# Attention output carried to the output projection by way of DRAM in place of transposes on TensorE

**Profile.** How to read it: one execution, slowest core, us unless ns; L and a number is a source line. 1 busy time by engine, 2 the same in 40 slices (tenths; PEclk the granted TensorE clock), 3 DMA queues, 4 the chain that set the end, 5 groups by cost and what they waited for, 6 DMA issues and landing times.

```text
span 1240.2 us, 23615 instructions
## 1 busy us (share of the span) xinstructions
PE 1141.1 (92%) x7461; PEld 499.8 (40%) x7461; DVE 1011.2 (82%) x3194; ACT 912.5 (74%) x2134; POOL 420.2 (34%) x631
## 2 busy tenths in 40 slices
PE   4499999999999999999999999999999999987664
PEld 2123433444345434543354334543454335334442
DVE  5688779888988888888888888888888888952898
ACT  3137767788777877687778777777868776876797
POOL 2013432235223521433223522252244321223586
PEclk9669989999999999999999999999999999999676
DMA  3832460305130333006020613033300611000123
GB/s 100 170 53 70 149 130 6 48 2 100 43 53 2 65 79 53 2 11 132 19 36 2 110 33 53 2 73 70 53 2 22 122 31 25 2 2 1 35 103 135
DMA packets 45818, 68.23 MB, mean 55 GB/s; under 512 B 10240, under 2 KB 27392, under 8 KB 45696
## 3 DMA queue, kind: packets, MB, share of 16 engines
q1 hardware_dynamic: 45696, 66.74, 25.6%
HBM read 41.81 MB, written 24.12 MB: 53 GB/s over the span
## 4 chain that ended last, share of the span: by engine, by line
PE 77%; POOL 6%; issue 5%; DVE 5%; ACT 4%; DMA 2%; SPq 1%; ACTq 0%; POOLq 0%; DVEq 0%
PE ps_o L622 22%; PE ps_t L604 19%; PE ps_m L590 19%; PE ps_m L575 4%; PE ps_m L547 4%; POOL qkv L1245 3%; PE ps_m L542 2%; PE ps_m L562 2%; ACT prob L792 2%; DVE masked L976 1%; PE ps_m L536 1%; POOL z_rstd L1195 1%; DVE maxes L980 1%; PE ps_m L569 1%; DMA qst<-max_rows 1%
## 5 line engine op out<-in xcount | busy, mean ns | idle before, releaser
L792 ACT ACTIVATE prob<-ps_t 128x512 f32<-128x512 f32 (+3 forms) x1536 | 685.2, 496 | 240.1 <-PE ps_t L604 236.4
L976 DVE CUSTOM_DVE_ANT_0 masked<-ps_m,causal 128x128 bf16<-128x128 f32 (+3 forms) x1024 | 445.9, 486 | 75.2 <-PE ps_m L590 70.0
L604 PE MATMUL ps_t<-qst,kst 99*128 99x512 bf16 (+3 forms) x1536 | 479.4, 330 | 5.6 <-DMA qst<-max_rows 3.7
L590 PE MATMUL ps_m<-kst,qst 96*128 96x512 bf16 (+3 forms) x1536 | 449.3, 336 | 21.9 <-DMA qst<-scratch 15.6
L980 DVE TENSOR_REDUCE maxes<-ps_m 128x1 f32<-128x512 f32 x512 | 331.0, 685 | 50.9 <-PE ps_m L590 47.0
L1210 POOL TENSOR_SCALAR_AFFINE_SELECT prob<-prob 128x512 f32<-128x512 f32 x256 | 162.6, 635 | 576.5 <-ACT prob L792 576.5
L622 PE MATMUL ps_o<-prob,vst 128*32 128x512 f32 (+3 forms) x3072 | 329.3, 501 | 4.2 <-ACT o_sb L801 2.7
L590 PEld LDWEIGHTS ps_m<-kst,qst 96*128 96x128 bf16 x1536 | 140.8, 99 | 276.6 <-issue 88.4
L604 PEld LDWEIGHTS ps_t<-qst,kst 99*128 99x128 bf16 x1536 | 147.7, 98 | 186.4 <-ACT prob L792 109.3
L622 PEld LDWEIGHTS ps_o<-prob,vst 128*32 128x32 f32 x3072 | 61.7, 108 | 129.0 <-issue 87.3
L976 DVE DVE_READ_ACCUMULATOR2_ANT maxes<- 128x1 f32 x1024 | 84.6, 83 | 0.0
(11 more groups left out here) (117 smaller groups left out, 888.6 us busy)
## 6 DMA issues: line engine op xcount, KB each, us to landing
qst<-scratch SPq DMA_DIRECT2D x192, 128.0 KB, 5.3
scratch<-parts SPq DMA_DIRECT2D x15, 768.0 KB, 6.0
rows<-in_L_attn_x_dram SPq DMA_DIRECT2D x8, 1024.0 KB, 8.5
kst<-scratch SPq DMA_DIRECT2D x48, 128.0 KB, 4.2
out_dram<-prob SPq DMA_DIRECT2D x8, 512.0 KB, 2.9
scratch<-parts SPq DMA_DIRECT2D x10, 384.0 KB, 3.9
out_dram<-s_sb SPq DMA_DIRECT2D x4, 512.0 KB, 2.9
out_dram<-resid SPq DMA_DIRECT2D x4, 512.0 KB, 2.9
```

The source lines that it names most:

```text
L590: last = pe.matmul(ring[:, n * length:(n + 1) * length], qst[u // 2][0:KROWS, NKV * (u % 2) + j, qt * P:(qt + 1) * P], kst[par][0:KROWS, j ...
L604: pe.matmul(ps_t[:, i % RING, q0:CHUNK], kst[par][:, head, kt * P:(kt + 1) * P], qst[u // 2][:, NKV * (u % 2) + head, c * CHUNK + q0:(c + ...
L792: act.activation(prob[:, n % 3, head, q0:CHUNK], ps_t[:, i % RING, q0:CHUNK], ACT.Exp, scale=DH ** -0.5).then_inc(exped, 1)
L976: last = dve.tensor_tensor_reduce(masked[:, i % 2, m * length:(m + 1) * length], view[:, m, :], causal[:, CHUNK - length:CHUNK], 1.0, NEG, ...
```

**Timings so far.**

| | us |
|---|---|
| median of 3 runs | 1239.49 (1237.39 to 1241.19) |
| the profiled execution's own time | 1242.46 |
| its span | 1240.2 |
| busy PE / DVE / ACT / POOL | 1141.1 / 1011.2 / 912.5 / 420.2 |
| share of the span | 92% / 82% / 74% / 34% |

**Reference program.**

```python
def _L0_attn_ref(x, w_q, w_k, w_v, w_o, norm_w):       # x: (8, 1024, 256); 16 heads of 16, 4 KV heads
    xn = x * jax.lax.rsqrt(jnp.mean(x * x, axis=-1, keepdims=True) + EPS) * norm_w
    q = (xn @ w_q).reshape(b, n, N_HEADS, D_HEAD).transpose(0, 2, 1, 3)
    k = (xn @ w_k).reshape(b, n, KV_HEADS, D_HEAD).transpose(0, 2, 1, 3)
    v = (xn @ w_v).reshape(b, n, KV_HEADS, D_HEAD).transpose(0, 2, 1, 3)
    ...
    scores = jnp.einsum('brknd,bkmd->brknm', q5, k) / scale      # q, k with rotary factors
    scores = jnp.where(causal, scores, jnp.float32(-jnp.inf))
    p = jax.nn.softmax(scores, axis=-1)
    s = jnp.einsum('brknm,bkmd->brknd', p, v)
    s = s.reshape(b, N_HEADS, n, D_HEAD).transpose(0, 2, 1, 3).reshape(b, n, d)
    return x + s @ w_o
...
    x = _layernorm(x + _L0_attn_ref(x, ...), axis=-1)
    x = _layernorm(x + _L0_ffn_ref(x, ...), axis=-1)    # int8 product with one scale for all of x
```

**Change tried.** Each half of a unit's output is copied to one of two o_sb buffers and stored to DRAM with its denominators. For each of four quarters of a batch (half of the heads, half of the queries) the denominators are fetched as 128x32, inverted on VectorE, stored again, and fetched broadcast over the 16 rows of each head, while the outputs are fetched straight into the layout with head columns on the partitions. GpSimd multiplies the two, and the projection reads sT, which is now as wide as the batch. The second unit's query stack is loaded apart from the first's, on the same queue, after other transfers. The last quarter of the last batch takes its last four heads by transposes, and its other four by a fetch and a reciprocal of their own. The "out" and "sT" jobs are gone.

```diff
-OUT_HEAD, JOB_HEAD, SIDE_HEAD = 2, 0, 2
+READ_HEAD, JOB_HEAD, SIDE_HEAD = 2, 0, 2
...
 
 STEP_ROOM = 384
-PE_ROOM = {"xT": 60, "kv": 180, "q": 180, "vT": 60, "out": 60, "sT": 60, "wo": 180}
-DVE_ROOM = {"kv": 160, "q": 160, "out": 160, "wo": 400}
+PE_ROOM = {"xT": 60, "kv": 180, "q": 180, "vT": 60, "wo": 180}
+DVE_ROOM = {"kv": 160, "q": 160, "wo": 400}
 
 
 MAX_STEP = 8
-OUT_STEPS = 2, 6
-ST_STEPS = 3, 5, 9, 11
-WO_STEPS = 4, 7, 10, 12
+WO_STEPS = 4, 6, 12, 14
 XT_STEPS = 13, 15, 16, 17
 KV_STEPS = 19, 21
...
 RESULT_LAG = 6
-SUMSQ_STEP = 3
-RMS_STEP = 7
-SCALE_STEPS = [8, 9, 14, 16]
+SUMSQ_STEP = 1
+RMS_STEP = 5
+SCALE_STEPS = [9, 11, 14, 16]
+INVERT_STEPS = [22, 34, 45, 5]
+JOIN_STEPS = [31, 40, 1, 10]
 PART_STEPS = [22, 23, 24, 25, 27, 30]
 
...
         prob = sb("prob", [P, 3, NKV, CHUNK])
+        w8_bf = prob[:, 1, 0].bitcast(BF16)[:, 0:HALVES * DM].rearrange("p (h n) -> p h n", h=HALVES)
         w8_sb = prob[:, 0].bitcast(I32).rearrange("p (h n) w -> p h (n w)", h=HALVES)
-        o_sb = sb("o_sb", [P, CHUNK])
-        denom_inv = sb("denom_inv", [P, 4, NKV])
-        s_sb = sb("s_sb", [P, TILES, DM])
-        sT = sb("sT", [P, HALVES, 2 * P])
+        o_sb = sb("o_sb", [P, 2, CHUNK])
+        denoms = sb("denoms", [P, 8 * CHUNK // P])
+        denom_inv = sb("denom_inv", [P, CHUNK])
+        sT = sb("sT", [P, HALVES, SEQ])
...
@@ -440,9 +443,56 @@
             def load_k(b, par):
                 load_stack(kst[par], 0, slice(0, NKV), K_ORDER, b, k_in)
 
-            def load_q(half, b):
-                for j, heads in enumerate((slice(0, NKV), slice(NKV, 8))):
-                    load_stack(qst[half], 1 + half, heads, Q_ORDER, b, q_in[2 * half + j])
+            def load_q(u, b):
+                half, j = divmod(u, 2)
+                load_stack(qst[half], 1 + half, slice(NKV * j, NKV * (j + 1)), Q_ORDER, b, q_in[u])
+
+            def store_output(i, b):
+
+                u, c = divmod(i, 2)
+                sp.wait_ge(o_read, b * 8 + i + 1)
+                sp.dma_start(outputs[b % 2, u, :, c * CHUNK:(c + 1) * CHUNK], o_sb[:, i % 2]).then_inc(o_stored[i % 2], 16)
+
+            def heads_of(k, b):
+
+                h, c = divmod(k, 2)
+                return outputs[b % 2, 2 * h:2 * h + 2, :, c * CHUNK:(c + 1) * CHUNK].rearrange("u (j d) n -> (u j) d n", d=VW)
+
+            def fetch_denoms(k, b):
+
+                h, c = divmod(k, 2)
+                sp.wait_ge(o_stored[c], b * 64 + 32 * h + 32)
+                if b or k:
+                    sp.wait_ge(inverse_out, 16 * (b * 4 + k))
+                sp.dma_start(denoms[:, :], heads_of(k, b)[:, DH].rearrange("a (g w) -> a g w", g=16)).then_inc(denoms_in, 16)
+
+            def store_inverse(k, b):
+
+                sp.wait_ge(inverted, b * 4 + k + 1)
+                if b or k:
+                    sp.wait_ge(s_in, 32 * (b * 4 + k))
+                sp.dma_start(inverses.rearrange("a (g w) -> (a g) w", g=16), denoms[:, :]).then_inc(inverse_out, 16)
+
+            def fetch_outputs(k, b):
+
+                h, c = divmod(k, 2)
+                cols = slice(c * CHUNK, (c + 1) * CHUNK)
+                sp.wait_ge(o_stored[c], b * 64 + 32 * h + 32)
+                if b:
+                    sp.wait_ge(full["wo"], b * 4 - 2 + 2 * c)
+                if b or k:
+                    sp.wait_ge(joined, b * 4 + k)
+                sp.dma_start(sT[:, h, cols], heads_of(k, b)[:, 0:DH]).then_inc(s_in, 16)
+                sp.wait_ge(inverse_out, 16 * (b * 4 + k) + 16)
+                sp.dma_start(denom_inv[:, :], inverses.unsqueeze(1).broadcast_to([8, DH, CHUNK])).then_inc(s_in, 16)
+
+            def fetch_half(b):
+
+                sp.wait_ge(o_stored[1], b * 64 + 48)
+                sp.wait_ge(full["wo"], b * 4)
+                heads = heads_of(3, b)[0:NKV]
+                sp.dma_start(sT[0:64, 1, CHUNK:SEQ], heads[:, 0:DH]).then_inc(half_in, 16)
+                sp.dma_start(half_inv, heads[:, DH:DH + 1].broadcast_to([NKV, DH, CHUNK])).then_inc(half_in, 16)
 
...
+                load_q(2, b)
+                if not first:
+                    store_output(7, b - 1)
+                load_q(3, b)
+                if not first:
+                    fetch_denoms(3, b - 1)
+                if first:
+                    load_x(range(2, NB // 2), x_in)
+                store_output(0, b)
+                if not first:
+                    store_inverse(3, b - 1)
+                    fetch_outputs(3, b - 1)
                 load_max(1, b)
                 if first:
-                    load_x(range(2, NB // 2), x_in)
+                    load_x(range(NB // 2, NB), x_in)
+                store_output(1, b)
+                store_output(2, b)
+                fetch_denoms(0, b)
                 load_max(2, b)
-                if first:
-                    load_x(range(NB // 2, NB), x_in)
+                store_inverse(0, b)
                 if not last:
                     store_parts(0, b + 1)
+                store_output(3, b)
+                if not last:
                     load_k(b + 1, 1 - par)
                     store_parts(1, b + 1)
-
                     wait_apart(sp, pv_done, b * STEPS + 2 * UNIT_STEPS)
                     load_q(0, b + 1)
+                fetch_outputs(0, b)
+                store_output(4, b)
+                fetch_denoms(1, b)
                 load_max(3, b)
+                store_inverse(1, b)
+                fetch_outputs(1, b)
                 if not last:
                     store_parts(2, b + 1)
+                    load_q(1, b + 1)
+                store_output(5, b)
+                if last:
+                    fetch_half(b)
+                store_output(6, b)
+                fetch_denoms(2, b)
+                if not last:
                     load_max(0, b + 1)
+                store_inverse(2, b)
+                fetch_outputs(2, b)
 
             every_batch(sp, batch)
 
@@ -520,7 +598,7 @@
                     else:
...
-                elif kind == "out":
-
-                    pe.wait_ge(o_read, b * 8 + i + 1)
-                    for t in range(4):
-                        last = pe.transpose(bank_[:, t * P:(t + 1) * P], o_sb[:, t * P:(t + 1) * P], ident[:, :])
-                elif kind == "sT":
-
-
-                    wait_read(pe, "out", 6 if isinstance(b, int) and b == NB - 1 and i < 2 else 7, b)
-                    for h in range(HALVES):
-                        for t in range(2):
-                            last = pe.transpose(bank_[:, (2 * h + t) * P:(2 * h + t + 1) * P],
-                                                s_sb[:, 2 * i + t, h * P:(h + 1) * P], ident[:, :])
                 elif kind == "wo":
-                    wait_read(pe, "sT", i, b)
+
+                    pe.wait_ge(joined, b * 4 + 3 + i // 2)
                     for t in range(2):
+                        at = (2 * i + t) * P
                         for h in range(HALVES):
-                            last = pe.matmul(bank_[:, t * DM:(t + 1) * DM], (xnT[:, h, i * 2 * P:] if tail else sT[:, h])[:, t * P:(t + 1) * P],
+                            last = pe.matmul(bank_[:, t * DM:(t + 1) * DM], sT[:, h, at:at + P],
                                              w_o_sb[:, h], start=h == 0, stop=h == HALVES - 1)
                 last.then_inc(full[kind], 1)
 
...
-            job("out", 7, b, 1, None, ring_bank("out", b, 7))
             pe.wait_ge(bank_read, NB * UNITS * NMB)
+            pe.wait_ge(o_read, NB * 8)
+            for t in range(4):
+                last = pe.transpose(banks_a[0][:, t * P:(t + 1) * P], o_sb[:, 1, t * P:(t + 1) * P], ident[:, :])
+            last.then_inc(last_full, 1)
+            for i in (0, 1):
+                job("wo", i, b, 1, None, banks_b[i])
+            pe.wait_ge(last_normal, 1)
+            for t in range(4):
+                last = pe.transpose(banks_a[1][:, t * P:(t + 1) * P], last_s[:, t], ident[:, :])
+            last.then_inc(last_full, 1)
+            pe.wait_ge(last_read, 1)
             for i in (2, 3):
-                job("sT", i, b, 1, None, banks_a[i])
-            for i in (2, 3):
-                job("wo", i, b, 1, None, banks_b[i - 2], True)
+                job("wo", i, b, 1, None, banks_b[i])
 
             pe.wait_ge(amax_done, NB + 1)
             pe.transpose(banks_a[0][:, 0:P], amax_row[:, :].to_broadcast([P, P]), ident[:, :]).then_inc(amax_spread, 1)
...
                 act.wait_ge(pv_done, b * STEPS + u * UNIT_STEPS + (4, UNIT_STEPS)[c])
-                if not (isinstance(b, int) and b == 0 and i == 0):
-                    act.wait_ge(full["out"], b * 8 + i)
-                act.activation(o_sb[:, :], ps_o[:, :], ACT.Copy).then_inc(o_read, 1)
+                n = b * 4 + i // 2
+                if n:
+                    act.wait_ge(o_stored[c], 16 * n)
+                act.activation(o_sb[:, i % 2], ps_o[:, :], ACT.Copy).then_inc(o_read, 1)
...
             b = NB - 1
             read_output(b, 7)
-            for i in (2, 3):
```

(126 more changed lines are left out.)

**Predicted.** TensorE was taken to bound the kernel, busy 396 of 400 us from 300 to 700 us. The sum was 1239.5 - 57 + 10 + 6 = 1198 us, shaded to 1196, with a range of 1176 to 1222 us.

**Outcome.** The edit cost 2.0% of the run time.

The changed kernel takes 1265.38 us (median of 4 runs, 1260.84 to 1275.49) against 1240.34 us for the kernel before in the same session. The ratio is 1.020, with a 95% interval of 1.017 to 1.024: slower by 2%, where 1196 us were forecast. The profiled execution (1275.49 us, span 1273.8 us) is the slowest of the four, 10 us above their median, so that losses read from its trace are on the large side.

The account below looks back on a forecast made before the run.

Parts of the forecast that it names:

- TensorE time that goes away should shorten the span nearly one for one.: Steady part, 300 to 700 us: with TensorE idle only 4 us, removed TensorE time was to come off the span.
- GpSimd has been busy a third of the time ... the round trips have several steps of room.: Batches: lightly used GpSimd and DMA engines, with steps of about 2.7 us, were to leave the round trips several steps.
- under 0.3: Steady part, 300 to 700 us: the busy share of the DMA engines, given as a reason that round trips have room.
- The count of the added work: Batches: 32 reciprocals of 128x32 on VectorE and 28 multiplies of 128x512 on GpSimd, 1.2 us each, plus more transfers.
- The strongest way to the other side: Single transfer queue: late row-maxima loads lose 2 us at 31 units; with GpSimd delay and tail about 1255 us; slower, 0.06.
- Together 57 us: TensorE: removing 256 transposes of o_sb (38.5 us) and 128 of s_sb (19 us) was to take away 57 us.
- I estimate 10 us of the 57: Batches: 10 us of the saving given back to waits for VectorE's banks, exponentials and masks delayed by GpSimd's multiplies.
- about 5 us more, and 1 us for the transposes: Tail: VectorE's four wo jobs behind two multiplies and a 512-column reciprocal, about 5 us; remaining transposes, 1 us.

**Why the prediction was wrong.**

**The main cause.** The kernel became slower because a multiply on GpSimd that waits for a DMA was put at step 31 of each batch, ahead of the split of the row maxima at step 32. The broadcast inverse denominators stand in the queue behind six query-stack loads of 128 KB, and GpSimd waits 6.3 to 7.7 us for them in seven of the eight batches. The split (GpSimd's cutting of the row maxima into three bf16 parts) then starts some 5 us late, TensorE, which has the transpose of these parts next in program order, stands still for 4.1 to 5.2 us, and its clock is granted at 1.2 and not 2.4 GHz for about 7 us, of which it works some 5.7. Moving that multiply to step 35, with nothing else changed, took the kernel from 1265.4 to 1221.3 us (from 1.020 to 0.983 of the kernel before, each measured beside it); putting it at step 32, behind the split, gave the same 1221.3 us; issuing the fetch ahead of the query stack, with the multiply left at step 31, gave 1227.1 us. All three keep every transfer, so the 34 MB more of them are not what made the kernel slower.

**"TensorE time that goes away should shorten the span nearly one for one."** The bound was right (TensorE was busy 396 of 400 us), and with the multiply at step 35 the change does save time: 1221.3 us against 1243.3 for the kernel before. But being busy 99% of the time tells that nothing made TensorE wait in the old order of work. It does not tell how much slack each of its partners had.

**"GpSimd has been busy a third of the time ... the round trips have several steps of room."** This is the step that failed, and it decided the sign. A third of busy time is an average; what mattered was what stands directly behind the new wait on that engine. The room was judged for the round trip as a whole and not for each leg: between the issue of the fetch (about 439.2 us in the third batch) and step 31 there was next to no room, as the query stack stood ahead in the queue. The program gave both facts, and the forecast used neither: the multiply's step 31 and the fetch behind the query stack stand in the diff, and the split comes at the ninth step (MAX_STEP = 8) of each 12-step unit, which is step 32 for the third. The share "under 0.3" of the DMA engines is an average of the same kind. In the slice of 430 to 440 us, in which the third batch's fetch was to be issued, it was 0.78 already in the kernel before (us, busy of PE, PEld, DVE, ACT and POOL, clock, DMA share, GB/s):

```profile
430.00:440.00 10.00, 9.99 (x57) 3.80 (x56) 7.51 (x20) 8.57 (x17) 2.38 (x3) 1.00 0.78 172
```

The count of the added work was near: the trace has 31 reciprocals of 128x32 and 30 multiplies on GpSimd, for 32 and 28 in the forecast.

**"The strongest way to the other side": loads of the row maxima that come late because they stand behind waits in the one queue, 2 us at each of 31 units, 1255 us.** The direction and roughly the size were those measured, by another mechanism. TensorE's wait for those loads grew only from 3.7 to 10.5 us, while its wait for GpSimd's split grew from 5.1 to 42.0 us. By its own terms the rival's time would be some 1260 us (1198 and 31 times 2), a little above the 1255 stated. Slower was given 6 chances in 100, so that the direction agrees is no merit of this rival's mechanism.

**"Together 57 us" removed from TensorE.** Mis-sized. The busy time of a group counts each run of four transposes at 0.60 us, but the next instruction starts after 0.43 us, since its beginning overlaps the tail. In the timeline before:

```profile
1033.30 0.60 PE L562 MATMUL ps_m<-ident,o_sb 128*128 128x128 f32 x4
1033.73 0.38 PE L604 MATMUL ps_t<-qst,kst 99*128 99x512 bf16 x1
```

96 runs of four at 0.43 us are 41 us. In four batches TensorE's busy time was 529.6 us before and 511.4 with the multiply at step 35, that is 4.6 us a batch less and not 7.1.

**"I estimate 10 us of the 57" given back.** Too small. With the multiply at step 35 and no stop, TensorE's idle time still rose from 4.0 to 13.7 us in four batches, 2.4 us a batch, in small waits: in these four batches the row maxima's loads grew from 0.7 to 3.7 us, the split from 0.8 to 3.1, and short gaps without a named releaser from 0.5 to 4.8. Half of what the transposes gave went there: these batches together gain 8.5 us, where 57 less 10 would be 23 or 24. So even the better order gains 22 us and not 42. The batches are not alike: of the 20.0 us between the spans of these two profiled executions 10.4 had come by the split in the third batch, and why the first batches gained more is not shown.

**The tail, "about 5 us more, and 1 us for the transposes".** Near in size. From the last product with V to the quantising scale it took 15.3 us before (1136.17 to 1151.45) and 19.7 after (1165.03 to 1184.74), 4.4 us more. But the pieces were not those assumed. The reciprocal over 512 columns is the longest piece on VectorE, but it began before the last product with V, and with its multiply it was done at 1166.6 us, when the transposes behind that product had just ended (1166.45). It added next to nothing:

```profile
1162.56 3.34 DVE L1134 RECIPROCAL rest<-rest 64x512 f32<-64x512 f32 x1
1165.94 0.68 DVE L1136 TENSOR_TENSOR sT<-sT,rest 64x512 f32<-64x512 f32 x1
```

Of the 4.4 us, 2.3 came between the last product with V and the last two output projections, which begin 6.0 us after it in place of 3.7: the transposes that they need begin at 1169.74 us, though their input is ready at 1167.2, since TensorE does the first two projections (3.6 us) ahead of them. The other 2.1 us came behind. There the last layer norm waits on GpSimd for 2.2 us behind four additions of a bias, though its input is ready at 1176.5 us:

```profile
1173.68 4.94 POOL L1343 TENSOR_TENSOR qkv<-rows,bias_sb 128x512 f32<-128x512 f32 x4
1176.29 0.25 DVE L1018 BATCH_NORM_AGGREGATE mean_var<-stats 128x2 f32<-128x6 f32 x2
1178.70 0.23 POOL L1276 TENSOR_SCALAR var_eps<-mean_var 128x4 f32<-128x4 f32 x1
```

Before, the same additions had ended at 1144.1 us and the same norm began at 1145.43, just as its input came. It is the main cause over again in small: work on a lightly used engine stands ahead of what others wait for.

**What the lower clock added.** Late in the stop in the third batch the granted clock falls to 0.50 of full speed, which is 1.2 and not 2.4 GHz, and stays there for about 6.8 us. Four batches with such stops carry 11.7 us more busy time (523.1 us) than the same work with the multiply at step 35 (511.4 us). The Trainium skill's page "TensorE: Matmul & The Clock Gate", in its Part 1, says that the throttled state is the default and that activity releases it. By that rule, a stop costs more than its own length; the trace agrees: 5.1 us of idle time a batch became 8.0 us.

**What to carry to other kernels.**

Before adding an operation that waits for a transfer to an engine with spare time, look at what stands right behind it in that engine's program, and who waits for that; the busy share says nothing of it. A multiply that waits 7 us ahead of the split of the maxima cost 44 us; one step later, behind the split, it waited at most 2.7 us and cost nothing that could be measured. For each new transfer, find what is queued ahead of it and give the consumer its step from the landing. And price removed matmuls by the distance between starts in the timeline, not by a group's busy time.

**What the hardware showed that was not expected.**

- A VectorE reciprocal of 64x512 fp32 took 3.34 us where the multiply of the same shape took 0.68 us, about five times as long. The Trainium skill's page "VectorE: DVE Perf Modes" ("First, the fixed hardware budget") describes the reciprocal as an iterative divide with a repeat count of 8, and the trace agrees that it is several times slower than a plain pass.
- A late transfer cost more than its own lateness. In the third batch the broadcast inverses landed 2.5 us after VectorE had the maxima ready, but the split began 5.4 us after that moment, because the multiply (1.26 us), a third part (1.15 us) and a mask (0.64 us) had piled up ahead of it.
- With the fetch issued ahead of the query stack the multiply waited 0 to 2.2 us at step 31 in place of 6.3 to 7.7, and TensorE stopped for no more than 1.0 us at the split, where it had stopped for 4.1 to 5.2. Small waits there are absorbed and long ones are not.
